# A two-layer attention and expert network on one core: one row of seven PSUM banks for the second layer

**Profiler page.** The page is one execution under the profiler, slowest core; times in us unless marked ns, Lnnn a source line. Parts: engine busy times, 40 slices in busy tenths (PEclk is TensorE's granted clock), DMA queues, the critical chain, the costliest instruction groups (busy, mean ns, idle before and its releaser), DMA issues.

```text
span 1446.6 us, 19134 instructions
## 1 busy us (share of the span) xinstructions
PE 1302.3 (90%) x6337; PEld 559.4 (39%) x6337; DVE 1054.9 (73%) x2243; ACT 832.9 (58%) x1633; POOL 183.0 (13%) x299
## 2 busy tenths in 40 slices
PE   4699889999999865899999999999999999999884
PEld 3354444444343423333334333333434333333332
DVE  4577877796545487688778879888878887887324
ACT  3235445545555401477777666777666776777660
POOL 5111020102010300100000120000130000000033
PEclk8679999999999965699999999999999999999996
DMA  4000000000000000000000000000000000000000
GB/s 101 23 23 23 23 1 23 23 1 1 1 1 1 1 0 1 1 1 1 1 1 1 1 1 8 1 1 1 1 8 1 1 1 1 1 1 1 1 8 8
DMA packets 10738, 10.85 MB, mean 8 GB/s; under 512 B 2856, under 2 KB 7520, under 8 KB 10640
## 3 DMA queue, kind: packets, MB, share of 16 engines
q1 hardware_dynamic: 9632, 8.84, 2.5%
q0 software_dynamic: 1008, 0.79, 0.3%
HBM read 3.66 MB, written 1.05 MB: 3 GB/s over the span
## 4 chain that ended last, share of the span: by engine, by line
PE 72%; DVE 15%; ACT 7%; issue 4%; POOL 2%; SPq 1%; DMA 0%; DVEq 0%; POOLq 0%; ACTq 0%
PE ps L763 25%; PE ps L744 17%; PE ps L664 8%; DVE MP L1209 6%; PE ps L740 5%; ACT PR L965 4%; PE ps L669 3%; PE ps L726 2%; PE ps L660 2%; PE ps L693 1%; DVE ps L1206 1%; PE ps L675 1%; PE ps L704 1%; PE ps L629 1%; POOL qc L1051 1%
## 5 line engine op out<-in xcount | busy, mean ns | idle before, releaser
L965 ACT ACTIVATE PR<-ps 128x512 f32<-128x512 f32 (+2 forms) x1344 | 698.4, 586 | 409.5 <-PE ps L744 213.8
L1209 DVE TENSOR_REDUCE MP<-ps 128x1 f32<-128x512 f32 x1216 | 767.6, 684 | 179.8 <-PE ps L664 132.0
L763 PE MATMUL ps<-PR,V 128*32 128x512 f32 (+2 forms) x2688 | 433.3, 604 | 1.2 <-ACT OS L853 0.7
L744 PE MATMUL ps<-Q,KO 64*128 64x512 f32 x1024 | 367.0, 471 | 27.1 <-ACT PR L965 21.1
L664 PE MATMUL ps<-KO,Q 64*128 64x512 f32 x1024 | 352.8, 449 | 18.0 <-DVE MP L1209 12.3
L744 PEld LDWEIGHTS ps<-Q,KO 64*128 64x128 f32 x1024 | 155.6, 188 | 359.1 <-ACT PR L965 290.2
L664 PEld LDWEIGHTS ps<-KO,Q 64*128 64x128 f32 x1024 | 164.9, 193 | 77.4 <-DVE MP L1209 39.0
L669 PE MATMUL ps<-KO,QO 96*128 96x512 f32 (+2 forms) x320 | 124.7, 431 | 26.1 <-DVE QO L1190 10.0
L740 PE MATMUL ps<-QO,KO 97*128 97x512 f32 (+3 forms) x320 | 140.6, 453 | 3.6 <-issue 1.3
L763 PEld LDWEIGHTS ps<-PR,V 128*32 128x32 f32 (+1 forms) x2688 | 73.6, 115 | 131.2 <-ACT PR L965 65.7
L740 PEld LDWEIGHTS ps<-QO,KO 97*128 97x128 f32 x320 | 60.9, 196 | 128.6 <-ACT PR L965 80.7
(11 more groups left out here) (191 smaller groups left out, 800.0 us busy)
## 6 DMA issues: line engine op xcount, KB each, us to landing
QO<-Q SPq DMA_DIRECT2D x72, 64.0 KB, 2.0
Q<-MR SPq DMA_DIRECT2D x64, 2.0 KB
result<-V SPq DMA_DIRECT2D x4, 256.0 KB, 2.3
H<-in_L_attn_wq SPq DMA_DIRECT2D x1, 512.0 KB, 3.4
HQT<-in_L_attn_wo SPq DMA_DIRECT2D x1, 512.0 KB, 5.8
ew<-in_L_ffn_expert_w POOLq DMA_DIRECT2D x1, 512.0 KB, 4.0
bq<-in_L_attn_bq POOLq DMA_DIRECT2D x12, 0.1 KB, 3.5
wd<-in_L_ffn_w_down SPq DMA_DIRECT2D x1, 176.0 KB, 4.7
```

What stands on the lines that cost most here:

```text
L744: m = nc.tensor.matmul(dst[:, :], KO1[rows, g, kt * P:(kt + 1) * P], Q1[rows, it, h // 2, :], start=True, stop=True)
L763: nc.tensor.matmul(dst, VO[layer][:, kt, g, :], PR[:, u % NP_RING, q0:QC], start=kt == 0, stop=kt == key_tiles(layer, c) - 1).then_inc(pv_ ...
L965: nc.scalar.activation(PR[:, u % NP_RING, q0:QC], ps[:, 8 - nb + u % nb, q0:QC], ACT.Exp, scale=SCALE[layer]).then_inc(exp_done, 1)
L1209: v.tensor_reduce(MP[:, buf, h, q, kc:kc + 1], bank[:, 0:w], AX, ALU.max).then_inc(free, 1)
```

**Old kernel.**

| what | value |
|---|---|
| median of 3 runs | 1450.37 us (1445.77 to 1450.75) |
| the profiled execution | 1448.44 us, span 1446.6 us, mean granted TensorE clock 0.932 |
| TensorE (PE) busy | 1302.3 us, 90% |
| VectorE (DVE) busy | 1054.9 us, 73% |
| ScalarE (ACT) busy | 832.9 us, 58% |
| GpSimd (POOL) busy | 183.0 us, 13% |
| first and last start of a second-layer score | 597.9 us, 1402.7 us |
| chain of waits that ended last | PE 72%, DVE 15%, ACT 7%, issue 4% |

**Reference program.**

```python
# layer 0: causal attention (8 heads, 2 kv groups, latent width 32), FP4-quantised gated FFN (352)
x = _layernorm(x + _L0_attn_ref(x, ...))
x = _layernorm(x + _L0_ffn_ref(x, ...))
# layer 1
def _L1_attn_ref(x, Wq, bq, Wk, bk, Wv, bv, Wo, bo):
    H, G = (16, 4)
    HD = D // H
    b, n, d = x.shape
    hpg = H // G
    q = (x @ Wq.T + bq).reshape(b, n, G, hpg, HD)
    k = (x @ Wk.T + bk).reshape(b, n, G, HD)
    v = (x @ Wv.T + bv).reshape(b, n, G, HD)
    scale = 1.0 / jnp.sqrt(jnp.float32(HD))
    scores = jnp.einsum('bqghd,bkgd->bghqk', q, k) * scale
    attn = jax.nn.softmax(scores, axis=-1)
    y = jnp.einsum('bghqk,bkgd->bqghd', attn, v).reshape(b, n, d)
    return y @ Wo.T + bo
x = _layernorm(x + _L1_attn_ref(x, ...))
x = _layernorm(x + _L1_ffn_ref(x, ...))      # 8 experts of 128x128, weights from a thresholded softmax
```

**Change tried.** From the first score of the second layer on, every step that needs a bank, score or side step alike, takes the next of one row of seven banks (5, 6, 7, 0, 1, 2, 3), in the order of the list of steps. It waits for whatever used that bank seven such steps before: the exponential if it was a score, or else the side step's last reader. Before that point the banks are given out as they were (scores of the first layer 6 and 7, side steps 0 to 3). The table of banks and of the wait of each step is made when the program is built. Bank 4 stays with the products. No matmul, copy or order of steps is changed.

```diff
         OUT_BANKS = (4, 5)
-        SCORE_BANKS = (2, 3)
+        SIDE_BANKS, SCORE_BANKS = (0, 1, 2, 3), (6, 7)
+        ALL_BANKS = (5, 6, 7, 0, 1, 2, 3)
...
-        side_free = [sem(f"side_free{b}") for b in range(NS)]
+        side_free = [sem(f"side_free{b}") for b in range(8)]
...
+        bank_of_side, bank_of_score, before_side, before_score, freed_at = [], [], [], [], []
+        freed_by = [(side_free[b], 1) if b in SIDE_BANKS else None for b in range(8)]
+        uses, turn, shared = [1] * 4 + [0] * 4, 0, False
+
+        for step in program:
+            is_score = step[0] == "scores"
+            if not is_score and not is_side(step):
+                continue
+            shared = shared or is_score and step[1] == 1
+            if shared:
+                bank = ALL_BANKS[turn % len(ALL_BANKS)]
+                turn += 1
+            elif is_score:
+                bank = SCORE_BANKS[len(bank_of_score) % len(SCORE_BANKS)]
+            else:
+                bank = SIDE_BANKS[len(bank_of_side) % len(SIDE_BANKS)]
+            (before_score if is_score else before_side).append(freed_by[bank])
+            (bank_of_score if is_score else bank_of_side).append(bank)
+            if is_score:
+                freed_by[bank] = (exp_done, len(bank_of_score) + 4)
+            else:
+                uses[bank] += 1
+                freed_by[bank] = (side_free[bank], uses[bank])
+                freed_at.append(freed_by[bank])
+
+        def released(k):
+
+            return freed_at[k]
...
-                pe.wait_ge(side_free[k % NS], n.side // NS + k // NS + 1)
-                bank = ps[:, k % NS, :]
+                if before_side[k] is not None:
+                    pe.wait_ge(*before_side[k])
+                bank = ps[:, bank_of_side[k], :]
...
-                nb = SCORE_BANKS[layer]
...
-                pe.wait_ge(exp_done, n.units + 4 + max(0, u + 1 - nb))
-                dst = ps[:, 8 - nb + u % nb, :]
+                if before_score[u] is not None:
+                    pe.wait_ge(*before_score[u])
+                dst = ps[:, bank_of_score[u], :]
```

More of the change, by code:

```diff
@@ L563, in walk @@
                             if row == 2 * LAT:
-                                sp.wait_ge(side_free[k % NS], n.side // NS + k // NS + 2)
+                                sp.wait_ge(*released(k))
                             for h in range(HG):
@@ L770, in walk @@
                 at, made_at, tails_at, tails = {}, {}, {}, 0
-                if not is_zero(n.side):
-                    for j in range(NS):
-                        pe.wait_ge(side_free[j], n.side // NS + 1)
                 for step in steps:
@@ L799, in walk @@
                             j = at[name]
-                            pe.wait_ge(side_free[j % NS], n.side // NS + j // NS + 2)
+                            pe.wait_ge(*released(j))
                             if kind == "max":
@@ L856, in side_item @@
                 kind = item[0]
-                bank = ps[:, k % NS, :]
+                bank = ps[:, bank_of_side[k], :]
                 tiles = bank.rearrange("p (q d) -> p q d", d=D)
-                free = side_free[k % NS]
+                free = side_free[bank_of_side[k]]
                 def full():
@@ L960, in walk @@
                         q0 = first_query(layer, c, kt)
-                        nb = SCORE_BANKS[layer]
                         act.wait_ge(score_full, n.units + u + 1)
                         act.wait_ge(pv_done, n.units + u + 1)
-                        nc.scalar.activation(PR[:, u % NP_RING, q0:QC], ps[:, 8 - nb + u % nb, q0:QC], ACT.Exp,
+                        nc.scalar.activation(PR[:, u % NP_RING, q0:QC], ps[:, bank_of_score[u], q0:QC], ACT.Exp,
                                              scale=SCALE[layer]).then_inc(exp_done, 1)
@@ L1069, in walk @@
                     if kind in BY_POOL:
-                        pool.wait_ge(side_free[k % NS], n.side // NS + k // NS + 2)
+                        pool.wait_ge(*released(k))
                         dst = of_parts(step)[0]
@@ L1076, in walk @@
                     if kind == "sum":
-                        pool.wait_ge(side_free[last % NS], n.side // NS + last // NS + 2)
+                        pool.wait_ge(*released(last))
                         sum_experts(step[1], 3 * (n.tiles + tiles))
@@ L1177, in side_item @@
                     return
-                bank, free = ps[:, k % NS, :], side_free[k % NS]
+                bank, free = ps[:, bank_of_side[k], :], side_free[bank_of_side[k]]
                 tiles = bank.rearrange("p (q d) -> p q d", d=D)
@@ L1349, in walk @@
                     if mine and own is not None and not (kind == "max" and own_kind == "max"):
-                        dve.wait_ge(side_free[own % NS], n.side // NS + own // NS + 2)
+                        dve.wait_ge(*released(own))
                         own = None
```

**After the run.** Faster: a run takes 2.7% less time than it did.

| | before | after |
|---|---|---|
| median | 1449.77 us (4 runs, 1445.77 to 1450.75) | 1410.09 us (4 runs, 1407.54 to 1414.07) |
| ratio | | 0.9734 (95% interval 0.9704 to 0.9763) |
| profiled execution, span | 1448.44, 1446.6 us | 1414.07, 1411.6 us |
| second-layer scores, first to last start | 597.9 to 1402.7 us | 598.7 to 1366.5 us |
| PE busy / DVE busy / ACT busy | 1302.3 / 1054.9 / 832.9 us | 1283.6 / 1053.5 / 829.8 us |

The change makes the kernel 2.7% faster, some 40 us. In the two traces all of it lies between the first and the last second-layer score: 804.8 us before, 767.9 us after. The stretch ahead of it and the tail behind it are each about 1 us longer than before.

The account below looks back on a forecast made before the run. TensorE was taken to bound the kernel from the first second-layer score on; 12 us saved for ScalarE, 7 us added for VectorE and 3 us saved in the last group made 8 us less, 1442 us, range 1424 to 1458 us.

Parts of the forecast that it names:

- That the change would be faster: From the first second-layer score on, only waits for a free bank move: 8 us less; faster by over 0.5%: 0.50.
- The room: TensorE's idle time from the first second-layer score on: about 3.1 us in each 100 us, about 30 us in all.
- The wait of a score: Second-layer scores waiting for an exponential on ScalarE: 20.2 us in 88 waits, 0.23 us each.
- The pair of a score and a max step every 0.49 us: Pace of second-layer steps, set against 0.50 us for an exponential and 0.64 us for a maximum; seven banks: about 3.5 pairs.
- the extra slack: A second-layer score may run half a pair, 0.24 us, further ahead of ScalarE than with three banks of its own.
- the saving of 12 us for ScalarE's waits: Second-layer scores waiting for exponentials: 12 of the 20 us of waits put as saved.
- New waits for VectorE: Side steps lose half a pair of slack and scores stand behind late maxima: 7 us of new waits added.
- The last group: Where the maxima run out, scores get up to seven banks instead of three: 3 of 8.3 us saved.
- The way to a slower end: VectorE's backlog decides: less slack in some 60 late spells costs 15 us, 1462 us; slower by over 0.5%: 0.20.

**Why the prediction was wrong.**

The main cause: TensorE issues second-layer scores in bursts of four between batches of products (a burst with the side steps in it and its batch is a round), and with three banks of their own the fourth score waited for the exponential of the first, to 1.18 us after it, in 153 of the 175 rounds that hold only scores and max steps. That is a matmul and an exponential one after the other on an idle ScalarE, not a ScalarE that is behind. With one row of seven banks the fourth score starts 0.64 us (median) after the first in rounds with three max steps and 0.81 us in those with four. The 39 rounds with three max steps or fewer gave 19.2 us, the 84 rounds with four 9.4 us, the other 132 rounds 7.4 us: 36 us in the whole rounds of the two traces, 39.7 us in the medians (1449.77 to 1410.09).

- **That the change would be faster, because only waits for banks move and PE sets the end: right.** VectorE's and ScalarE's busy time on maxima and exponentials stayed within 2 us, and the whole difference lies between the first and the last second-layer score.
- **The room, put at about 30 us from PE's idle share: wrong, and the step that broke the range.** The idle share itself was read rightly (31.4 us over all second-layer scores), but it is no ceiling. Of the 37.0 us that this stretch got shorter, 21.7 came out of time in which PE was shown busy (773.4 to 751.6 us) with no work changed, since the record of the matmul ahead covers part of a wait. The starts within one round show what the busy share hides: the fourth score started 0.38 us behind the matmul ahead of it, where matmuls that nothing holds start beside it or 0.23 us behind it. The change alone took 40 us out of a room said to be 30.
- **The wait of a score, read as ScalarE being behind by 0.23 us in 88 places: wrong in its mechanism.** The 0.23 us named per wait is only what was left after the modelled end of the matmul ahead; the fourth score came 0.37 to 0.54 us sooner once it had a bank. And it was the latency of one exponential, not its rate: in the kernel before with exponentials over half the columns (1412.1 us), ScalarE sat idle before the round's first exponential just the same, and the fourth score moved from 1.18 to 0.97 us. That step is 0.21 us for 256 elements fewer, 0.82 ns each; the page "ScalarE: Activation LUTs" of the Trainium skill, in "Rules for kernel authors", budgets about 0.83 ns per element, and the measurement agrees. The pair of a score and a max step every 0.49 us, from which the prediction reckoned the extra slack, is not TensorE's own pace either: it comes from a stretch behind a projection in which seven exponentials of 0.50 us ran back to back and the scores followed them, while pairs that nothing holds start 0.23 to 0.34 us apart. So the saving of 12 us for ScalarE's waits was mis-sized about twofold: outside the last two groups of heads the stretch got 25 us shorter.
- **New waits for VectorE, put at 7 us: wrong.** PE's named waits on VectorE's maxima went from 4.5 to 5.6 us, and rounds with five or six max steps got no longer (168.7 to 166.6 us); the weight loads did wait for VectorE more (20.3 to 42.5 us), beside TensorE's work. Averaged over a pair the side steps lose half a bank; that in a round with few of them the scores use what is free, and in one with many the side steps, fits this but was not measured by itself. The cost is real where a side bank is taken away for good: with four banks for scores and three for side steps, fixed, the kernel took 1471.5 us, 22 us more than before.
- **The last group, put at 3 us: the mechanism was right, that scores there get more than three banks, the size was off.** The last two groups, which take 96.3 us before, gave 11.6 us. A kernel without any sharing, with the split four to three from there on and three to four ahead of it, took 1435.5 us, 14 us less than before (some 10 of them in these two groups), so about a quarter to a third of the gain needs no shared row at all.
- **The way to a slower end, that VectorE's waits decide at 1462 us: did not come.** Side steps short of banks are what the fixed split of four to three shows, at 1471.5 us.

Other kernels bear this out. With the row cut to six banks the rounds with three max steps were back at 2.61 us and their fourth score at 1.18 us (medians), and the kernel took 1458.8 us; three banks for scores and three for side steps, fixed, took 1502.0 us. So a round of seven steps needs the seventh bank; that eight would do the same for the rounds with four max steps was not run. And at one number of banks the shared row beat the fixed split by 43 us (six) and by 40 and 61 us (seven, against three to four and four to three). The shorter exponential alone brought 37.5 us and the row of seven 39.7; with both the kernel took 1395.4 us, 23 us more than the two gains added up would give, so they share a good part of their cause. Not settled: how the 5.3 us came about in the 80 rounds that hold projections, transposes or expert steps, and 5 us that two groups of heads gained, in the kernel with the two fixed splits, where its split was still the old one.

**What to carry to other kernels.**

Where a producer issues in bursts, count the buffers against the burst, not against the ratio of the rates: in this kernel three banks for the four scores of a burst held the fourth until the first bank had gone through producer and consumer (1.18 us, where it starts at 0.6 to 0.8 once it has a bank), in nearly every burst and with an idle consumer. A fixed split between kinds of steps must fit the mix of each burst; where the mix changes, one row in the order of issue did better over the whole kernel than either fixed split of as many banks tried here, and it can be had where the order is fixed when the program is built. Measure the room by the times between starts of one round, not by busy shares.

**What the runs showed of the hardware that was not expected.**

- Time in which TensorE waits can be shown as busy: over the second-layer scores its busy time fell from 773.4 to 751.6 us with the same matmuls.
- From the first score of a round to the reuse of its bank takes 1.18 us with an exponential over 512 columns and 0.97 us over 256, on an idle ScalarE; by VectorE, from the first max step of a round to the reuse of its bank, 1.31 us with the split four to three.
- Two of these 64-row matmuls start together when nothing holds them: in the kernel before, the first two of a round start within 0.01 us of each other in 173 of the 175 rounds that hold only scores and max steps, and such pairs follow each other every 0.23 to 0.34 us. The 0.45 to 0.47 us that the rows give as the mean of one say nothing of this.
